# First layer's attention: first scores of the next sequence ahead of the last products, five sequences to a pass of TensorE's loop, values placed by GpSimd

**Trace summary.** The page is one execution under the profiler, slowest core; times in us unless marked ns, Lnnn a source line. Parts: engine busy times, 40 slices in busy tenths (PEclk is TensorE's granted clock), DMA queues, the critical chain, the costliest instruction groups (busy, mean ns, idle before and its releaser), DMA issues. The chain is left out here.

```text
span 5793.4 us, 210456 instructions
## 1 busy us (share of the span) xinstructions
PE 5118.5 (88%) x86640; PEld 4263.3 (74%) x86640; DVE 4018.5 (69%) x7792; ACT 3094.2 (53%) x5689; POOL 3341.8 (58%) x2013
## 2 busy tenths in 40 slices
PE   5888888888499999999999999999999997788858
PEld 3777777777388888888888888888888885455536
DVE  3565555655588888888888888888888886444443
ACT  1333333333266666666666666666666664566631
POOL 0110100100499999999999999999999995222110
PEclk8999899999799999999999999999999998888967
DMA  1000000000222222222222322232222221000000
GB/s 38 3 3 3 3 3 3 3 3 3 62 75 63 62 68 76 62 63 75 69 63 62 82 63 61 62 83 61 63 64 68 63 61 35 2 0 0 0 4 15
DMA packets 362896, 239.47 MB, mean 41 GB/s; under 512 B 146950, under 2 KB 358548, under 8 KB 361628
## 3 DMA queue, kind: packets, MB, share of 16 engines
q1 hardware_dynamic: 360044, 230.80, 16.3%
q10 hardware_dynamic: 2480, 3.02, 0.2%
HBM read 24.56 MB, written 4.21 MB: 5 GB/s over the span
## 5 line engine op out<-in xcount | busy, mean ns | idle before, releaser
L1151 POOL TENSOR_TENSOR b_rnorm<-b_ss,neghalf 128x16 f32<-128x16 f32 x384 | 1117.8, 2911 | 74.0 <-DVE b_ss L1645 62.9
L1147 POOL TENSOR_TENSOR b_rot<-b_t 128x1024 f32<-128x1024 f32 x384 | 907.2, 2363 | 138.3 <-DVE b_t L1634 135.1
L368 POOL TENSOR_TENSOR a_k_diag<-a_k_parts,a_head_rows 128x1024 fp32r<-128x1024 f32 x64 | 119.8, 1894 | 1204.6 <-PE psum L475 1195.5
L1632 DVE TENSOR_TENSOR b_t<-psum,b_cosg 128x1024 f32<-128x1024 f32 x384 | 470.2, 1224 | 442.1 <-ACT b_sq L1512 438.9
L1156 POOL TENSOR_TENSOR b_qk<-b_rot,b_rnorm 128x1024 f32<-128x1024 f32 x384 | 731.1, 1904 | 55.1
L1512 ACT ACTIVATE b_sq<-psum 128x1024 f32<-128x1024 f32 x384 | 393.7, 1025 | 497.5 <-PE psum L1267 497.4
L1262 PE MATMUL psum<-b_w_hi,b_xT_parts 128*128 128x512 f32 x1152 | 523.6, 455 | 24.4 <-issue 17.8
L1639 DVE TENSOR_REDUCE b_ss<-b_sq 128x16 f32<-128x1024 f32 x384 | 463.8, 1208 | 0.0
L1267 PE MATMUL psum<-b_w_hi,b_xT_parts 128*128 128x512 f32 x1152 | 457.4, 397 | 0.0
L1263 PE MATMUL psum<-b_w_lo,b_xT_parts 128*128 128x512 f32 x1152 | 455.3, 395 | 0.0
L1346 PE MATMUL psum<-b_wo,b_oT 128*128 128x128 f32 x3072 | 425.2, 281 | 1.3 <-ACT b_oT L1530 0.8
(11 more groups left out here) (235 smaller groups left out, 12518.6 us busy)
## 6 DMA issues: line engine op xcount, KB each, us to landing
b_v_win<-b_v SPq DMA_DIRECT2D x2304, 65.0 KB
b_v_win<-b_v SPq DMA_DIRECT2D x1152, 32.5 KB
oa<-XR SPq DMA_DIRECT2D x1024, 2.0 KB
xcur<-X SPq DMA_DIRECT2D x96, 128.0 KB, 2.0
b_wqkv<-in_L_ffn_Wqkv_dram SPq DMA_DIRECT2D x6, 1536.0 KB, 6.9
b_wo<-in_L_ffn_Wo_dram SPq DMA_DIRECT2D x12, 256.0 KB, 2.9
out_dram<-X SPq DMA_DIRECT2D x4, 512.0 KB, 3.2
b_w<-in_L_ffn_W_dram SPq DMA_DIRECT2D x6, 341.0 KB
```

The costliest lines, as they stand in the source:

```text
L1147: nc.gpsimd.tensor_tensor(rot[:, i, :, :], t1[:, i, :, :], t2[:, i, :, :], ALU.add).then_inc(rot_done, 1)
L1151: nc.gpsimd.tensor_tensor(rnorm[:, i, :], ss[:, i, :], neghalf[:, :], ALU.pow).then_inc(rn_done, 1)
L1632: nc.vector.tensor_tensor(t14, x4, tab(cosg, slice(0, BD), BD), ALU.mult)
```

**Starting point.**

| what | value |
|---|---|
| device time, median of 3 | 5807.24 us (5806.76 to 5808.75) |
| the profiled execution | 5795.35 us, span 5793.4 us |
| TensorE busy over the span | 5118.5 us (88%) |
| VectorE, ScalarE, GpSimd busy | 4018.5, 3094.2, 3341.8 us |
| 100 to 700 us: TensorE busy, granted clock | 517.02 us of 600, 0.93 |
| 100 to 700 us: VectorE, ScalarE, GpSimd busy | 351.71, 196.59, 54.82 us |

**Reference program.**

```python
r = jnp.arange(S)                                   # B, S, D = 16, 256, 128; H, hd = 16, 8
rel = jnp.clip(r[:, None] - r[None, :], -64, 64) + 64
q, k, v = (proj(Wq), proj(Wk), proj(Wv))            # x @ W, split in heads
a_q, a_k, a_v = Eq[rel], Ek[rel], Ev[rel]
content = jnp.einsum('bhld,bhmd->bhlm', q, k)
rel_k = jnp.einsum('bhld,lmd->bhlm', q, a_k)
rel_q = jnp.einsum('bhmd,lmd->bhlm', k, a_q)
pos_pos = jnp.einsum('lmd,lmd->lm', a_q, a_k)
attn = jax.nn.softmax((content + rel_k + rel_q + pos_pos) * hd ** -0.5, axis=-1)
out = jnp.einsum('bhlm,bhmd->bhld', attn, v) + jnp.einsum('bhlm,lmd->bhld', attn, a_v)
```

**Patch.**

- TensorE's loop runs 3 passes of five sequences, where it ran 15 passes of one. The other engines still loop by one sequence.
- scores(0), its maxima and the first half of its exponentials are moved from the start of a pass to the end of the pass before, ahead of outputs(3).
- The key projections and the value projection go into scores(1), the query blocks ahead of and into the first half of scores(2), key blocks to four places.
- The values are placed by GpSimd, where ScalarE did it.
- The next x is loaded by a DMA on the queue of the stores, behind the third group's stores, where GpSimd copied it from X.

```diff
-                      "loop": (["x"] + qs + ks + ["v"] + y(0) + rk(1) + qb + y(1) + kb[:4] + y(2) + kb[4:6] + rk(0)
-                               + kb[6:] + y(3)),
+                      "loop": (["x"] + qs + ks + ["v"] + y(0) + rk(1) + qb + y(1) + kb[:4] + y(2) + rk(0) + kb[4:]
+                               + y(3)),
...
-                        i = 0 if part == "first" else b + 1
-                        nc.gpsimd.tensor_copy(xcur[:, :, :], X[:, bass.ds(i * LT, LT), :]).then_inc(x_copied, 1)
...
+                        r, number = ring_fill(part, b, "v")
+                        pool.wait_ge(ring_free[r], number + 1)
+                        if part == "loop":
+                            r, number = ring_fill(part, b, y(3)[-1])
+                            pool.wait_ge(ring_full[r], number)
+                            nc.gpsimd.tensor_tensor(pause[:, :], ones[:, 0:1], ones[:, 0:1], ALU.mult)
+                        for t in range(LT):
+                            for hh in range(2):
+                                for hq in range(2):
+                                    quarter = v_next[:, t, (2 * hh + hq) * 4 * HD:(2 * hh + hq + 1) * 4 * HD]
+                                    last = nc.gpsimd.tensor_copy(value_blocks(t, hh, hq),
+                                                                 quarter.rearrange("p (h d) -> p h d", d=HD)[:, None, :, :]
+                                                                 .broadcast_to((P, NWIN // 2 + 1 - hq, 4, HD)))
+                        last.then_inc(values_ok, 1)
...
-                            pe.wait_ge(x_copied, 1 if part == "first" else b + 2)
+                            pe.wait_ge(x_copied, 16 if part == "first" else b * 16 + 32)
...
-                        def scores(g, blocks=()):
+                        def scores(g, seq):
 
                             lt, hg = g // 2, g % 2
                             if g == 0:
-                                pe.wait_ge(queries_ok, b + 1)
+                                pe.wait_ge(queries_ok, seq + 1)
                             if lt == 0:
-                                pe.wait_ge(diag_ok, b * 4 + 2 * hg + 2)
-
-                            if g == 2:
-                                for name in rk(1)[6:]:
-                                    out_of(name)
-                            blocks = iter(blocks)
+                                pe.wait_ge(diag_ok, seq * 4 + 2 * hg + 2)
+
+                            if g == 1:
+                                pe.wait_ge(exp_done, seq * 8 + 2)
+
+                            def between(i):
+
+                                if g == 1 and i == 0:
+                                    turn(0, 1)
+                                if part != "loop":
+                                    return
+                                if g == 1 and i in (1, 3):
+                                    project_groups(ks[i // 2:i // 2 + 1], wk_rep)
+                                if g == 1 and i == 4:
+                                    project_v()
+                                if g == 2 and i < 4:
+                                    spread_block(qb[4 + i])
+                                if g == 3 and i < 2:
+                                    spread_block(kb[2 + i])
+                                if g == 0 and i < 4:
+                                    spread_block(kb[4 + i])
+
                             o = [score[:, kq, :].rearrange("p (h m) -> p h m", h=8) for kq in range(4)]
...
-                                spread_block(next(blocks, None))
...
-                                        spread_block(next(blocks, None))
+                                        between(4 * mt + 2)
...
                             for mt in range(LT):
                                 contents(2 * mt)
+                                between(4 * mt)
+
+                                if hg == 0:
+                                    for name in rk(lt)[4 * mt + 2:4 * mt + 4]:
+                                        out_of(name)
                                 contents(2 * mt + 1)
+                                between(4 * mt + 1)
                                 add_relative_keys(mt)
+                                between(4 * mt + 3)
...
                             for name in qb[6:]:
                                 out_of(name)
                             relative_keys(0)
-                            for name in rk(0)[6:]:
+                            for name in kb[2:4]:
                                 out_of(name)
+                            scores(0, 0)
                             return
                         ahead = part == "loop"
-                        scores(0)
                         if ahead:
                             turn_x()
+                        turn(0, 0)
+                        if ahead:
                             out_of("x")
                             project_groups(qs, wq_rep)
-                            pe.wait_ge(diag_ok, b * 4 + 4)
-                            project_groups(ks, wk_rep)
-                        turn(0, 0)
-                        if ahead:
-                            project_v()
-                        turn(0, 1)
-                        scores(1)
+                        scores(1, b)
                         outputs(0)
                         relative_keys(1)
                         turn(1, 0)
+                        if ahead:
+                            spread_block(qb[0])
+                            spread_block(qb[1])
                         turn(1, 1)
-                        scores(2, qb if ahead else ())
+                        if ahead:
+                            spread_block(qb[2])
+                            spread_block(qb[3])
+                        scores(2, b)
                         outputs(1)
                         turn(2, 0)
+                        if ahead:
+                            spread_block(kb[0])
+                            spread_block(kb[1])
                         turn(2, 1)
-                        scores(3, kb[:4] if ahead else ())
+                        scores(3, b)
                         outputs(2)
-                        if ahead:
-                            spread_block(kb[4])
-                            spread_block(kb[5])
-                        turn(3, 0)
                         if ahead:
                             for name in qb[6:]:
                                 out_of(name)
                             relative_keys(0, slice(0, 4))
+                        turn(3, 0)
+                        if ahead:
+                            relative_keys(0, slice(4, 8))
                         turn(3, 1)
                         if ahead:
-                            relative_keys(0, slice(4, 8))
-                            spread_block(kb[6])
-                            spread_block(kb[7])
+                            for name in kb[2:4]:
+                                out_of(name)
+                            scores(0, b + 1)
                         outputs(3)
 
-                        if ahead:
-                            for name in rk(0)[6:]:
-                                out_of(name)
-
                     sequence("first", 0)
-                    with pe.Fori(0, B - 1) as b:
-                        sequence("loop", b)
+                    with pe.Fori(0, (B - 1) // 5) as i:
+                        for j in range(5):
+                            sequence("loop", i * 5 + j)
                     sequence("last", B - 1)
...
-                        def next_values():
...
+                        def exps(g, half, seq):
+                            act.wait_ge(bias_ok, seq * 8 + 2 * g + 2)
+                            for h in range(4 * half, 4 * half + 4):
+                                last = nc.scalar.activation(
+                                    probs[:, h, :].rearrange("p (k m) -> p k m", k=4),
+                                    score[:, :, h * 64:(h + 1) * 64], ACT.Exp,
+                                    bias=nbias[:, 1, h:h + 1], scale=SCALE_A)
...
                             next_queries()
-                            next_values()
+                            exps(0, 0, 0)
                             return
                         ahead = part == "loop"
                         if ahead:
                             turned_x()
-                        exps(0)
+                        exps(0, 1, b)
+                        turns(0, 0)
                         if ahead:
                             high_parts(qs, q_next)
+                        turns(0, 1)
+                        if ahead:
                             high_parts(ks, k_parts)
-                        turns(0, 0)
-                        if ahead:
+
+                            act.wait_ge(values_ok, b + 1)
                             projected_v()
-                        turns(0, 1)
                         for g in range(1, 4):
```

(86 more changed lines are left out.)

**Effect.** Run time went down by 3.4%.

The changed kernel takes 5611.14 us, median of four runs (5604.08 to 5614.55), beside 5807.99 us before: ratio 0.9657, 95% interval 0.964 to 0.9674, so 197 us less. Forecast were 5627 us, in a range of 5575 to 5685.

What follows compares the result with a forecast made beforehand. TensorE was taken as the bound in the first layer's attention. Savings of about 14.8 us less 2.8 us given back made net 12 us a sequence, 15 times: 180 us, so 5627 us, range 5575 to 5685.

Steps and rivals of the forecast that it cites:

- TensorE is the bound: First layer's attention, 15 passes of 88.7 us: TensorE bounds, the other engines have idle time; its idle time can be won.
- The jump back costs 6.4 us: TensorE's loop end: 3.57 us idle plus about 2.8 us slow clock; four of five jumps go, 5.1 us a sequence.
- The key projections wait 3.1 us: Wait for the queries' low parts: scores put between save 3.1 us plus about 1.2 us of slow clock.
- The wait for the exponentials goes when the query blocks come early: VectorE takes maxima only after spreading query blocks; of 3.3 us about 2.5 go, plus some 2.9 of slow clock.
- The values on GpSimd are hidden: Eight value copies on GpSimd take 6 to 7 us, hidden under about 14 us of other TensorE work.
- x lands about 1 us late: Next x's load, behind 16 stores, lands 1 us late; with query-block waits and slow clock, 2.8 us given back.
- The strongest way to the other side: Five times longer loop body: fetch stalls TensorE 13 us or more a sequence, about 5825 us; chance of slower 0.05.

Runs made afterwards that it cites:

- before, ScalarE's order swapped: Kernel before, with the high parts of the queries copied between the two halves of the first exponentials, not behind all eight: 5773.08 us, ratio 0.9944.
- before, query blocks early: Kernel before, with two query blocks spread after each second-group transpose and the last four in the first half of scores(2): 5762.91 us, ratio 0.9927.

**Why the time fell by as much as forecast, and where the reasons were wrong.**

The main cause is that the next sequence's first scores, with four of their eight exponentials, run ahead of the last products. With the scores moved, and with them only the values placed by GpSimd, x loaded by DMA, the value projection put into scores(1) and the key blocks in their new order, the kernel went from 5804.31 to 5673.3 us: 131 of the 197 us. Counted over 14 sequences, TensorE's idle time fell in it from 12.0 to 7.7 us a sequence. The largest piece is the wait ahead of the key projections, which fell from 3.1 to 0.7 us (9.5 us in 14 waits). ScalarE has four of the first eight exponentials behind it by then and copies the high parts of the queries as soon as they are projected. The waits of 0.4 to 0.5 us ahead of the key blocks and of the query projections are gone too, 1.3 us a sequence. The stretch at the change of sequence stayed nearly as long, 45.9 us in 14 where it was 51.1. The granted clock rose from 0.93 to 0.95.

The placing of the values was not tried alone. In the kernel before it was not what anything waited for: ScalarE ended it at 715.63 and then stood idle for 8.48 us:

```profile
711.26 4.37 ACT L624 COPY a_values<-a_v_next 128x544 f32<-128x544 f32 x8 [7.77 <-PE psum L515]
724.10 0.37 ACT L593 COPY xT<-psum 128x256 f32<-128x256 f32 x1 [8.48 <-PE psum L395]
```

So the move gives nothing by itself. By the order of the work it keeps ScalarE free for the exponentials that now stand near it; no run tried that. The rest adds up: the query blocks gave 44 us when moved alone, the key projections 14 us and five sequences to a pass 9 us when put back alone; 131 + 44 + 14 + 9 = 198. (The 44 us were measured on the kernel before, the other two on the changed one.)

Idle time and clock show the two parts of the gain. Each row is counted over 14 sequences, from the first to the last transposes of x in the profiled execution:

| kernel | median us | us a sequence | of these TensorE idle | granted clock |
|---|---|---|---|---|
| before | 5807.99 | 87.8 | 12.0 | 0.93 |
| before, ScalarE's order swapped | 5773.08 | 85.9 | 11.4 | 0.94 |
| before, query blocks early | 5762.91 | 85.7 | 11.4 | 0.94 |
| before, five to a pass | 5729.39 | 82.9 | 9.2 | 0.95 |
| moved scores with what stays beside them | 5673.3 | 79.8 | 7.7 | 0.95 |
| changed, key projections back | 5624.74 | 76.7 | 5.9 | 0.97 |
| changed, one to a pass | 5619.91 | 76.0 | 5.9 | 0.97 |
| changed, x early, one to a pass | 5615.37 | 76.2 | 5.9 | 0.97 |
| changed | 5611.14 | 75.0 | 5.4 | 0.98 |
| changed, x early | 5570.52 | 72.6 | 3.3 | 0.98 |

A sequence became 12.8 us shorter. Of these 6.6 us were idle time. The busy part went from 75.8 to 69.7 us with the same products. By the granted clock 0.07 of 87.8 us were lost before and 0.02 of 75.0 are lost now, so about 4.6 us of the 6.1 are the clock's; where the rest comes from was not traced.

The steps of the prediction, one by one:

- **TensorE is the bound.** Right: from run to run the time followed TensorE's idle time and clock, as the table shows.
- **The jump back costs 6.4 us, so five sequences to a pass save 5.1 us a sequence (76 us).** Right for the kernel before, where this alone saved 85 us. Wrong for the changed kernel, where putting it back costs 9 us. The jump there falls on the wait for x: with x loaded earlier, putting the jump back costs 45 us. The step that failed was to price the jump in the schedule of before and add it to a schedule that puts another wait at the same place. By the Trainium skill, "Runtime: NRT & Kernel Launch", section on instruction fetch mechanics, prefetch is purely sequential, and a taken branch whose target lies outside the window already fetched stalls until that code has been loaded. The traces agree as to the stall: 3.4 to 4.7 us of idle time with each jump of the kernel before, none of that size within five sequences of straight code.
- **The key projections wait 3.1 us; with scores between them that goes, 4.3 us a sequence (65 us).** The wait went, the reason was wrong. With the keys put back behind the queries the kernel lost 14 us only. The wait was mostly ScalarE working off eight exponentials (3.03 us) ahead of the high parts; letting four of them wait on the kernel before halved it and gave 31 us. The prediction read who released TensorE (VectorE's low parts) and did not ask what that had waited for.
- **The wait for the exponentials goes when the query blocks come early, 5.4 us a sequence (81 us), less 1 us for blocks that wait for VectorE.** Right in kind, too large: alone it gave 44 us net, 3 us a sequence against 4.4. The wait fell as forecast, from 3.3 to 0.57 us. The new waits for VectorE were 1.6 us, and in some passes the clock dropped in their neighbourhood instead. In the new schedule it goes the same way: from the moved scores alone to the changed kernel the wait for the exponentials fell from 48.8 to 11.3 us (100 to 1200 us), and 23.7 us of waiting for VectorE came in.
- **The values on GpSimd are hidden.** Right: eight copies took 4.63 us (6 to 7 were forecast), and TensorE never waited for them.
- **x lands about 1 us late.** Mis-sized: 2.6 us (37.0 us in 14 waits) and slow clock behind it. The order of the queue was read rightly: 16 stores hold it for 8.45 us, and x lands 2.1 us after its issue, 10.8 us behind the start of these stores, while TensorE had ended its last products 8.1 us behind it. Issuing x ahead of the third group's stores takes 41 us off.
- **The strongest way to the other side, a body five times as long that stalls on its fetch.** It did not happen: five sequences to a pass alone took 85 us off.

So 180 us forecast against 197 measured is no proof of the reckoning. Jump, key projections and query blocks were put at 76, 65 and 81 us and measured as 9, 14 and 44. Against these 155 us too much stand the 131 us of the moved scores, which had no term of their own in the sum. (They are net of the late x, for which the sum had taken off a part of its 42 us.) That the two sides came within 17 us of each other was luck.

What stays open: within the 131 us, the shares of the moved scores, of ScalarE's freed order and of the new order of the key blocks were not separated on the chip. The short waits ahead of the key blocks were 11.9 us in 14 sequences before, which is a small part of it in idle time. The values' move was not tried alone.

**What to carry to other kernels.**

When a wait is released by an engine, follow that engine back one step: it may be late through its own order of work, and a swap of two of its operations can be had for nothing (31 us here). Do not add savings priced in the old schedule when the change moves them to one place: two delays at one point cost the longer of the two, and both must go before either pays (4.5 and 9 us singly, 49 together). A small load that the next step needs goes ahead of a batch of stores on its queue.

**What the runs showed of the hardware.**

More than a third of the gain was clock (about 4.6 of 12.8 us a sequence). Behind the idle stretches of 3.1 to 3.6 us the products mostly ran at 1.2 GHz for some microseconds, behind the new one of 2.7 to 2.9 us too (eight transposes 1.92 us), while behind a wait of 1.41 us of the changed kernel they stayed at 2.4 GHz (eight 128-column products in 1.05 us). Not every gap did the same in each pass: with the query blocks early on the kernel before, eight such products behind a wait of 1.40 us took 1.91 us. A gap shortened to half brought clock back as well. With ScalarE's order swapped, the wait ahead of the key projections fell from 3.1 to 1.6 us, the idle time of TensorE as a whole by 0.6 us a sequence only, and the busy time of the same products by 1.3 us.

A jump back of TensorE's loop stood as 3.4 to 4.7 us of idle time (51.1 us in 14 jumps of the kernel before).

GpSimd placed the eight blocks of values in 4.63 us, where ScalarE took 4.37 us: for this strided copy it is hardly slower.
